# Tables by source and zeros for pads moved out of the node phase, nodes scaled one group later, counting passes spread over the radial steps

## The chip, the core and the metric

The kernel runs on one core of a Trainium2 chip. That core has five engines with a queue each: TensorE (PE, matmuls; its weight loads are PEld), VectorE (DVE), ScalarE (ACT), GpSimd (POOL) and SyncE (SP). Sixteen DMA engines move data; SyncE issues the plain transfers and GpSimd the indirect ones (gathers and scatters of rows by a list of indices). The engines run side by side and meet at semaphores. The metric is the device time of one execution in microseconds (us), as the median of several.

## What is computed

A graph network on 6250 nodes with 256 features and 106250 edges, in two layers. `src` and `dst` are the two ends of each edge; `dst` is sorted.

```python
# layer 0: messages from the source node, weighted by the edge, summed by destination
src = node_in[edge_src]; s0 = src[:, :64]; s1 = src[:, 64:].reshape(-1, 64, 3)
out0 = alpha * (einsum('ei,io->eo', s0 * a0, w_00_0) + inv_sqrt3 * einsum('eim,em,io->eo', s1, a1, w_11_0))
out1 = alpha * (einsum('ei,io,em->eom', s0, w_01_1, a1) + einsum('eim,io->eom', s1 * a0[:, :, None], w_10_1))
h = silu(edge_len_emb @ fc_w1 / sqrt(10)) * SILU_NORM
messages = concatenate([out0, out1], 1) * (h @ fc_w2 / sqrt(64))          # the radial factor
x = layernorm(x + segment_sum(messages, edge_dst) / sqrt(16))
# layer 1: sums over both directions, then a gate
h = batchnorm(x) * gamma + beta
a_in  = segment_sum((h @ W_in + b_in)[src] * iw, dst)
a_out = segment_sum((h @ W_out + b_out)[dst] * ow, src)
xi = concatenate((a_in, a_out), 1) @ W_x2i + b_x2i;  hh = h @ W_h2h
h = new_gate + sigmoid(..) * (h - new_gate);  x = layernorm(x + h)
```

## The kernel before

The program is written by hand, engine by engine. Each engine's order is the order of its block in the code; nothing reorders it. A `Chain` counts an engine's own steps, and `ordered` waits for the step itself before the next one. Nodes lie in NB = 49 blocks of 128; edges in tiles of 128, T = 928 of them with the pads that make each block of nodes start on a pair of tiles. The phases, in order of time:

- **Radial steps** (0 to about 182 us). 104 steps, each for 1024 edges: TensorE multiplies the embeddings (L775), ScalarE applies silu (L592), GpSimd multiplies by the second layer's weights (L478), VectorE sums (L1074, `radial`). Four buffers link them. Into the first 64 steps are woven passes over all edges that count how many go to each of 48 blocks: ScalarE's sign passes by destination (L605, one in each of the first 48 steps) and VectorE's passes by source (L1068, `count_source`, three in four steps). After 64 steps VectorE and TensorE make the tables by destination (L1086 to L1113), then the last 40 steps run.
- **Records** (to 200). VectorE puts together the edge records (L1131 to L1134), SyncE writes them to DRAM (L334). VectorE waits for that write before ScalarE and VectorE clear the sums (L618, L1195).
- **Main loop** (to 1415). SyncE reads the sorted list (L344, 58 rounds of 8 reads) ahead of everybody. GpSimd gathers rows of x (L527, 16 in a round, in four buffers of a group of four tiles each), ScalarE and VectorE make weights and products, TensorE sums them by one-hot matrices (L820, L822), VectorE adds to the sums in SBUF (L1187).
- **Node phase** (to 1548). VectorE first makes the tables by source: which row of the list by source each block starts at, which rows are pads, which block each pair of tiles belongs to (L1241 to L1282, L1311 to L1319), with three small matmuls of TensorE (L831, L856, L860) among the blocks. Meanwhile TensorE turns each block (L837), ScalarE copies it (L648), TensorE multiplies by the weights (L846), VectorE adds x (L1299) and takes statistics (L1301). After seven blocks (a group, BG = 7, there are seven) VectorE gathers the statistics (L1288), ScalarE takes the square root (L640), VectorE the reciprocal (L1292) and scales the seven blocks (L1305). SyncE loads x for a group into one of two buffers (L355), writes the finished rows (L359), and writes 2 x 128 rows of zeros over each of PADN = 104 places in DRAM where pads may lie (L370, 264 KB each, from SBUF).
- **Second loop** (to 2742): rows of the nodes by destination are scattered to the places of the list by source (L561), for which GpSimd waits until all the zeros have landed. Then the third loop (to 4040) sums in both directions, and the last phase makes the gates and the output.

Names of the semaphores: `by_src[...]` are the steps of the tables by source, `node[...]` those of the node phase, `s_x1` counts groups that are scaled, `s_pad_zeros`, `s_pad_rows`, `s_padded` belong to the zeros, `k["sums"]` counts groups of tiles that TensorE has summed.

## Time and profile before

| what | us |
| --- | --- |
| median of 3 runs (4196.39 to 4198.03) | 4196.7 |
| the profiled execution | 4201.9 |
| its span in the profile | 4200.1 |
| first 64 radial steps, tables by destination, last 40 steps end at | 119.6, 131.4, 181.9 |
| main loop ends, first add of the node phase, last scaling ends | 1415.5, 1433.8, 1548.5 |

The profile is of one execution and a little longer than the median. The busy share of an engine over the whole span says little here, since each phase hangs on another engine; the table's times cut the span into stretches, and each is read by itself.

### The profile page before, as it was taken

How to read it: one execution, taken by the hardware profiler on the slowest of the kernel's cores; microseconds unless marked ns; L12 is line 12 of the kernel's file. 1: busy time of each engine (PE TensorE's matmuls, PEld its weight loads, DVE VectorE, ACT ScalarE, POOL GpSimd, SP SyncE). 2: the span in 40 equal slices, each digit the busy share in tenths (PEclk: the TensorE clock that was granted, in tenths of full speed). 3: DMA queues.
4: the chain of work that ended last, by engine and by line, in shares of the span. 5: the costliest groups of instructions: out<-in, count | busy, mean ns of one | idle time of the engine just before them, and what ended most of it. 6: DMA issues, size and time to landing. Idle time of an engine off the chain costs nothing.

```text
span 4200.1 us, 73024 instructions
## 1 busy us (share of the span) xinstructions
PE 3069.1 (73%) x12374; PEld 2299.6 (55%) x12375; DVE 2888.7 (69%) x7343; ACT 1790.1 (43%) x5460; POOL 3005.5 (72%) x3106
## 2 busy tenths in 40 slices
PE   6567777777777677666666666668888888888876
PEld 2255555555555565444554455547777767555532
DVE  8588888999989765555555555556666666565567
ACT  8366666666666423333333333322222222233335
POOL 7577777777777327777777777777777777776654
PEclk9789999999999888788778877889999999999999
DMA  3145554333333592222222222257888878665555
GB/s 107 56 103 109 109 110 106 102 102 103 103 102 102 155 285 102 102 103 102 103 102 102 102 102 103 102 181 244 251 241 248 245 244 247 186 184 169 173 161 201
DMA packets 386340, 614.91 MB, mean 146 GB/s; under 512 B 180498, under 2 KB 206844, under 8 KB 386044
## 3 DMA queue, kind: packets, MB, share of 16 engines
q0 software_dynamic: 133632, 366.51, 28.7%
q1 hardware_dynamic: 252668, 247.96, 19.5%
q8 instruction: 13, 0.21, 0.0%
q14 instruction: 27, 0.22, 0.0%
HBM read 421.83 MB, written 192.40 MB: 146 GB/s over the span
## 4 chain that ended last, share of the span: by engine, by line
PE 24%; issue 21%; POOL 16%; DMA 16%; DVE 11%; ACT 5%; DVEq 4%; ACTq 1%; POOLq 1%; SPq 1%
POOL rows_buf L527 13%; DMA edge_rows<-rows_buf,idx_out 8%; PE ps L946 5%; PE ps L886 4%; PE ps L956 4%; DMA msg<-edge_rows 3%; PE ps L975 3%; DMA rows_buf<-in_x,idx_stage 2%; DMA rows_buf<-x_rows,idx_stage 2%; POOL msg L478 2%; PE ps L871 2%; DVE msg L1335 2%; ACT rows_buf L660 2%; PE ps L820 1%; PE ps L822 1%
## 5 line engine op out<-in xcount | busy, mean ns | idle before, releaser
L527 POOL DMA_INDIRECT rows_buf<-x_rows,idx_stage x928 | 955.8, 1030 | 320.3 <-issue 230.6
L527 POOL DMA_INDIRECT rows_buf<-in_x,idx_stage x928 | 909.6, 980 | 315.5 <-issue 274.0
L561 POOL DMA_INDIRECT edge_rows<-rows_buf,idx_out x928 | 915.6, 987 | 301.6 <-issue 202.2
L820 PE MATMUL ps<-rows_buf,onehot_w 128*128 128x256 f32 x1856 | 578.6, 393 | 361.8 <-ACT onehot_w L634 160.6
L660 ACT ACTIVATE rows_buf<-ps,srt 128x257 f32<-128x257 f32 x928 | 399.5, 476 | 796.7 <-PE ps L886 526.3
L629 ACT ACTIVATE msg<-rows_buf,srt 128x64 f32<-128x64 f32 x2088 | 523.8, 334 | 396.8 <-DMA rows_buf<-in_x,idx_stage 393.5
L690 ACT ACTIVATE onehot_w<-onehot,srt 128x128 f32<-128x128 f32 x928 | 296.4, 390 | 827.8 <-DVE onehot L1451 800.4
L946 PE MATMUL ps<-rows_buf,onehot_w 128*128 128x257 f32 x1856 | 481.5, 405 | 197.8 <-ACT onehot_w L690 154.3
L820 PEld LDWEIGHTS ps<-rows_buf,onehot_w 128*128 128x128 f32 x1856 | 335.6, 190 | 491.0 <-issue 257.5
L886 PE MATMUL ps<-acc,onehot 128*128 x1856 | 578.5, 468 | 4.3 <-ACT rows_buf L660 4.3
L822 PE MATMUL ps<-msg,onehot 128*128 128x256 f32 x1856 | 554.8, 380 | 0.0
L946 PEld LDWEIGHTS ps<-rows_buf,onehot_w 128*128 128x128 f32 x1856 | 356.4, 199 | 298.1 <-DVE acc L1441 180.1
L871 PE MATMUL ps<-ident,loc_stage 128*128 128x128 f32 x928 | 180.5, 327 | 403.7 <-DVE loc_stage L1326 403.4
L886 PEld LDWEIGHTS ps<-acc,onehot 128*128 128x128 f32 x1856 | 426.0, 241 | 75.1 <-issue 5.1
L956 PE MATMUL ps<-msg,wbig 128*128 128x257 f32 x1856 | 439.8, 385 | 2.3 <-DVE acc L1446 2.0
L871 PEld LDWEIGHTS ps<-ident,loc_stage 128*128 128x128 f32 x928 | 119.3, 160 | 497.3 <-DVE loc_stage L1326 486.9
L956 PEld LDWEIGHTS ps<-msg,wbig 128*128 128x128 f32 x1856 | 356.8, 193 | 62.4 <-DVE acc L1446 8.3
L822 PEld LDWEIGHTS ps<-msg,onehot 128*128 128x128 f32 x1856 | 354.0, 191 | 50.2
L1364 DVE COPY rows_buf<-srt 128x4 f32 (+1 forms) x232 | 40.0, 173 | 436.3 <-DMA edge_rows<-rows_buf,idx_out 436.1
L1187 DVE TENSOR_TENSOR acc<-acc,ps 128x512 f32 x468 | 316.8, 677 | 4.9 <-PE ps L822 4.4
L634 ACT ACTIVATE onehot_w<-onehot,srt 128x128 f32<-128x128 f32 x928 | 292.8, 386 | 6.8 <-DVE onehot L1208 6.8
L1218 DVE TENSOR_TENSOR prod<-rows_buf,srt 128x192 f32<-128x192 f32 x928 | 271.1, 354 | 5.7
(245 smaller groups left out, 4173.4 us busy)
## 6 DMA issues: line engine op xcount, KB each, us to landing
msg<-edge_rows SPq DMA_DIRECT2D x232, 516.0 KB, 3.8
edge_rows<-prod SPq DMA_DIRECT2D x104, 258.0 KB, 7.9
gate_parts<-msg SPq DMA_DIRECT2D x49, 512.0 KB, 2.9
srt<-gate_parts SPq DMA_DIRECT2D x49, 512.0 KB, 6.0
rows_buf<-in_x,idx_stage POOLq DMA_INDIRECT x928
edge_rows<-rows_buf,idx_out POOLq DMA_INDIRECT x928
rows_buf<-x_rows,idx_stage POOLq DMA_INDIRECT x928
srt<-rec_list SPq DMA_DIRECT2D x464, 8.0 KB
```

What stands on the lines that cost most here:

```text
L527: pool.indirect_dma_start(out=rows_buf[:, U * r + u, 0:width], out_offset=None, in_=table, in_offset=bass.IndirectOffsetOnAxis(ap=idx_stag ...
L561: pool.indirect_dma_start(out=rows_dram, out_offset=bass.IndirectOffsetOnAxis(ap=idx_out[:, r, u:u + 1], axis=0), in_=rows_buf[:, U * r + ...
L629: nc.scalar.activation(msg[:, r % 2, u, MUL * (m + 1):MUL * (m + 2)], rows_buf[:, U * r + u, 0:MUL], ACT.Copy, scale=cm)
L660: nc.scalar.activation(rows_buf[:, U * r + u, 0:XD], ps[2 + u][:, 0:XD], ACT.Copy, scale=w).then_inc(o["ready"], 1)
L690: ins = nc.scalar.activation(onehot_w[:, r % 2, u, :], onehot[:, r % 2, u, :], ACT.Copy, scale=w)
L820: pe.matmul(bank[:, 0:D], onehot_w[:, r % 2, u, :], rows_buf[:, U * r + u, 0:D], start=u % 2 == 0, stop=False, skip_group_check=True)
L822: ins = pe.matmul(bank[:, D:2 * D], onehot[:, r % 2, u, :], msg[:, r % 2, u, :], start=False, stop=u % 2 == 1, skip_group_check=True)
L871: ins = pe.transpose(ps[r % 2][:, P * u:P * u + P], loc_stage[:, r % 2, u:u + 1].to_broadcast([P, P]), ident[:, :])
L886: pe.matmul(ps[2 + u][:, 0:XD], onehot[:, r % 2, u, :], acc[:, bass.ds(AD * blocks[2 * r + u // 2], XD)], start=True, stop=True).then_inc( ...
L946: ins = pe.matmul(bank[:, 0:XD], onehot_w[:, r % 2, u, :], rows_buf[:, U * r + u, 0:XD], start=u % 2 == 0, stop=u % 2 == 1, skip_group_che ...
L956: ins = pe.matmul(bank[:, 0:XD], hot_out[:, n % 2, u, :], out_ring[n % 3][:, XR * u:XR * u + XD], start=u % 2 == 0, stop=u % 2 == 1, skip_ ...
L1187: V.tensor_tensor(to, to, ps[pair][:, :], ALU.add).then_inc(k0["added"], 1)
```

## The change

1. ScalarE's 48 sign passes are spread over 64 radial steps (six in eight steps instead of eight in eight). VectorE's 48 counting passes by source are spread over 96 steps (two in four instead of three in four): 32 before the tables by destination, 16 after them.
2. The tables by source are made by VectorE and TensorE right behind the records; their results wait in `wbig`'s unused part (`block_src_0`) and in a tile of their own (`pad_rows`). The node weights lie denser in `wbig` (`w_node`) for that.
3. The zeros are put into DRAM once (`zero_dram`) in the first microseconds, and SyncE copies them from there to the 104 places, two after each round of the main loop, once it has read the list.
4. Four passes of VectorE over the fields of the sorted list become seven simpler ones of GpSimd (`source_fields`), behind the first block of the node phase.
5. In the node phase, group i is scaled after the second block of group i + 1, and ScalarE takes its square root after the second copy of group i + 1.

```diff
-SIGN_STEPS = 6
+SIGN_STEPS = 8
+SIGNS_PER = 6
...
+        zero_dram = nc.dram_tensor("zero_rows", [2 * P, XR], F32, kind="Internal").ap()
...
             sp.dma_start(behind, zeros[:, 0:(T - T0) * FD]).then_inc(s_zeroed, 16)
+            sp.dma_start(zero_dram.rearrange("(p j) f -> p (j f)", j=2), pad_zeros).then_inc(s_pad_zeros, 16)
...
+            sp.wait_ge(s_pad_zeros, 16)
+            sp.wait_ge(s_pad_rows, 1)
+            with sp.Fori(0, PADN // 2) as k:
+                wait_here(loops["l0"]["sums"], R + 1 + R * k)
+                sp.load(start_regs[0:2], pad_rows[0:1, bass.ds(2 * k, 2)])
+                for n in range(2):
+                    at_row = sp.snap(start_regs[n], min_val=0, max_val=SPARE + 2 * P * (NB - 1))
+                    sp.dma_start(rows_dram[bass.ds(at_row, 2 * P), :].rearrange("(p j) f -> p (j f)", j=2),
+                                 zero_dram.rearrange("(p j) f -> p (j f)", j=2)).then_inc(s_padded, 16)
...
             for i in range(NG):
-                pads(2 * i)
-                if 2 * i + 1 < PADN // (2 * R):
-                    pads(2 * i + 1)
                 sp.wait_ge(s_x1, i + 1)
...
+            own.ordered(nc.gpsimd.memset(pad_zeros, 0.0))
             own.ordered(nc.gpsimd.memset(zeros, 0.0))
...
+            def source_fields():
+                f = [srt[:, 0:T, n] for n in range(FD)]
+                pool.wait_ge(by_src["keys"], 2)
+                own.step(nc.gpsimd.tensor_scalar(f[SRCL], f[SLOC], float(P), None, ALU.is_lt))
+                own.ordered(nc.gpsimd.tensor_scalar(f[VALID], f[SLOC], 0.0, None, ALU.is_ge))
+                own.ordered(nc.gpsimd.tensor_tensor(f[VALID], f[VALID], f[SRCL], ALU.mult))
+                own.ordered(nc.gpsimd.tensor_scalar(f[SRCL], f[KEY], -float(P), None, ALU.mult))
+                own.step(nc.gpsimd.tensor_tensor(f[SRCL], f[SRCL], f[DIN], ALU.add))
+                own.ordered(nc.gpsimd.tensor_scalar(f[KEY], f[KEY], -float(NB), None, ALU.add))
+                own.ordered(nc.gpsimd.tensor_tensor(f[KEY], f[KEY], f[VALID], ALU.mult))
+                pool.sem_inc(by_src["valid"], 1)
...
                 nc.gpsimd.memset(acc_v[:, b, XD:AD], 0.0).then_inc(node["ones"], 1)
+                if b == 0:
+                    source_fields()
...
-                own.loop(i, 8)
+                own.loop(i, SIGNS_PER)
...
-                if b % BG == BG - 1:
-                    deviations(node["var"], b // BG + 1, node["sd"])
+                if b % BG == 1 and b > BG:
+                    deviations(node["var"], b // BG, node["sd"])
+            deviations(node["var"], NG, node["sd"])
...
-            with dve.Fori(0, TABLE_STEP * 2) as i:
-                own.loop(i, 3)
+            def radial_steps(i, base, trips):
+                own.loop(i - base, 2)
                 for n in range(4):
                     radial(4 * i + n, n)
-                    if n < 3:
-                        count_source(3 * i + n)
+                    if n % 2 == 0:
+                        count_source(2 * i + n // 2)
...
-            with dve.Fori(TABLE_STEP * 2, STEPS // 4) as i:
+            with dve.Fori(TABLE_STEP * 2, (NB - 1) // 2) as i:
+                radial_steps(i, TABLE_STEP * 2, (NB - 1) // 2 - TABLE_STEP * 2)
+            with dve.Fori((NB - 1) // 2, STEPS // 4) as i:
                 for n in range(4):
                     radial(4 * i + n, n)
...
+            def normalise(i):
+                dve.wait_ge(node["sd"], i + 1)
+                own.ordered(V.reciprocal(rstd[:, :], rstd[:, :]))
                 for j in range(BG):
+                    own.step(V.tensor_scalar(acc_v[:, BG * i + j, 0:D], xin[i % 2][:, j, :], mv[:, j, 0:1],
+                                             rstd[:, j:j + 1], ALU.subtract, ALU.mult))
...
                     own.step(V.bn_stats(stats[:, j, :], xg[:, j, :]))
+                    if i and j == 1:
+                        normalise(i - 1)
                 own.settle()
-                normalise(node["var"], node["sd"], i + 1)
```

The order of instructions on VectorE where a group of the node phase ends, before (`mv` are mean and variance, `rstd` the reciprocal deviations, `rows_buf` the loaded x):

```order
L1299 TENSOR_TENSOR rows_buf<-rows_buf,ps 128x256
L1301 BN_STATS stats<-rows_buf 128x6
L1288 BN_AGGR mv<-stats 128x2 x7
L1292 RECIPROCAL rstd<-rstd 128x7
L1305 TENSOR_SCALAR acc<-rows_buf,mv,rstd 128x256 x7
L1299 TENSOR_TENSOR rows_buf<-rows_buf,ps 128x256
```

and now:

```order
L1331 BN_AGGR mv<-stats 128x2 x7
L1324 TENSOR_TENSOR rows_buf<-rows_buf,ps 128x256
L1326 BN_STATS stats<-rows_buf 128x6
L1324 TENSOR_TENSOR rows_buf<-rows_buf,ps 128x256
L1326 BN_STATS stats<-rows_buf 128x6
L1312 RECIPROCAL rstd<-rstd 128x7
L1314 TENSOR_SCALAR acc<-rows_buf,mv,rstd 128x256 x7
L1324 TENSOR_TENSOR rows_buf<-rows_buf,ps 128x256
```

Two adds of the next group now stand ahead of the reciprocal and the scaling.

SyncE's queue between the reads of the list and the loads of nodes, before (`edge_rows` is the list by source in DRAM, `prod` the zeros in SBUF); eight such writes follow each load of the registers:

```order
L340 COMPARE_AND_BRANCH
L355 DMA rows_buf<-in_x 128x7x256 x2
L367 TENSOR_LOAD start_dst
L369 ISA
L370 DMA edge_rows<-prod 128x516
```

and now:

```order
L360 ISA
L360 TENSOR_LOAD pad_rows
L362 ISA
L363 DMA edge_rows<-zero_rows 16x4128
L362 ISA
L363 DMA edge_rows<-zero_rows 16x4128
L358 REGISTER_ALU
L358 COMPARE_AND_BRANCH
L370 DMA rows_buf<-in_x 128x7x256 x3
L374 DMA x_rows<-acc 128x7x257
```

The writes of zeros have become a loop of 52 rounds with a wait in each (L360), ahead of the loads of nodes; they read DRAM in 16 pieces of 4128 words, where before they read 128 rows of 516 words from SBUF.

ScalarE's loop over the first radial steps, its last steps and its end, before (`msg` is the silu, `acc<-acc,half_row` the sign pass):

```order
L592 ACTIVATE msg<-ps 128x512
L605 ISA
L605 ACTIVATE acc<-acc,half_row 128x832
L590 REGISTER_ALU
L591 REGISTER_ALU
L592 ACTIVATE msg<-ps 128x512
L605 ISA
L605 ACTIVATE acc<-acc,half_row 128x832
L596 REGISTER_ALU
L596 COMPARE_AND_BRANCH
```

and now:

```order
L608 ACTIVATE msg<-ps 128x512
L622 ISA
L622 ACTIVATE acc<-acc,half_row 128x832
L606 REGISTER_ALU
L607 REGISTER_ALU
L608 ACTIVATE msg<-ps 128x512
L606 REGISTER_ALU
L607 REGISTER_ALU
L608 ACTIVATE msg<-ps 128x512
L612 REGISTER_ALU
L612 COMPARE_AND_BRANCH
```

Steps 7 and 8 of each trip have no sign pass any more; there are eight trips instead of six.

## Rows read from the trace of the kernel before

**Rows 1.** The page: the chain of work that ended last, by line.
```profile
POOL rows_buf L527 13%; DMA edge_rows<-rows_buf,idx_out 8%; PE ps L946 5%; PE ps L886 4%; PE ps L956 4%; DMA msg<-edge_rows 3%; PE ps L975 3%; DMA rows_buf<-in_x,idx_stage 2%; DMA rows_buf<-x_rows,idx_stage 2%; POOL msg L478 2%; PE ps L871 2%; DVE msg L1335 2%; ACT rows_buf L660 2%; PE ps L820 1%; PE ps L822 1%
```

**Rows 2.** Stretches: busy us (instructions) by engine, granted clock, DMA share, GB/s.
```profile
15.40:119.60 104.20, 67.87 (x120) 20.12 (x118) 91.70 (x161) 84.25 (x162) 79.96 (x63) 0.92 0.25 77
...
222.10:1415.50 1193.40, 868.51 (x3712) 689.57 (x3712) 1069.49 (x3074) 792.70 (x3007) 900.14 (x919) 0.99 0.41 104
1415.50:1433.80 18.30, 5.70 (x35) 5.26 (x34) 16.05 (x29) 2.34 (x4) 5.52 (x13) 0.80 0.62 203
1433.80:1548.50 114.70, 83.22 (x560) 79.27 (x560) 64.42 (x207) 28.55 (x53) 15.59 (x90) 0.80 0.97 293
```

**Rows 3.** ScalarE in order: start us, us, line, tiles, shape, count.
```profile
22.07 0.61 ACT L592 ACTIVATE msg<-ps 128x512 f32<-128x512 f32 x1
...
23.52 0.61 ACT L592 ACTIVATE msg<-ps 128x512 f32<-128x512 f32 x1
...
26.41 0.60 ACT L592 ACTIVATE msg<-ps 128x512 f32<-128x512 f32 x1
```

**Rows 4.** VectorE in order, end of the first 64 radial steps.
```profile
105.96 1.41 DVE L1074 TENSOR_REDUCE acc<-msg 128x512 f32 x2 [0.24 <-DVE acc L1068]
...
112.45 1.41 DVE L1074 TENSOR_REDUCE acc<-msg 128x512 f32 x2 [0.24 <-DVE acc L1068]
```

**Rows 5.** GpSimd in order, the last 40 radial steps.
```profile
133.09 17.23 POOL L478 TENSOR_TENSOR msg<-msg,fc_row 128x512 f32<-128x512 f32 x14 [0.44 <-ACT msg L592]
```

**Rows 6.** TensorE in order, its wait for the third embeddings.
```profile
35.47 3.69 PE L775 MATMUL ps<-prod,rows_buf 128*128 128x512 f32 x8 [2.92 <-DMA rows_buf<-in_emb]
```

**Rows 7.** VectorE in order, behind the writing of the records.
```profile
200.46 0.50 DVE L1161 TENSOR_SCALAR wbig<-wbig 128x128 f32<-128x128 f32 x3 [10.55 <-DMA rec_list<-acc]
```

**Rows 8.** VectorE in order: table work, and the fourth group of nodes.
```profile
1423.39 0.18 DVE L1251 TENSOR_SCALAR msg<-ps 128x49 int32<-128x49 f32 x1
...
1426.72 1.82 DVE L1275 SCALAR_TENSOR_TENSOR srt<-srt 128x928 f32<-128x928 f32 x1
...
1481.43 0.42 DVE L1299 TENSOR_TENSOR rows_buf<-rows_buf,ps 128x256 f32<-128x256 f32 x1
...
1488.62 0.42 DVE L1299 TENSOR_TENSOR rows_buf<-rows_buf,ps 128x256 f32<-128x256 f32 x1 [0.34 <-PE ps L846]
...
1490.89 2.35 DVE L1305 TENSOR_SCALAR acc<-rows_buf,mv,rstd 128x256 f32<-128x256 f32 x7
1495.27 0.42 DVE L1299 TENSOR_TENSOR rows_buf<-rows_buf,ps 128x256 f32<-128x256 f32 x1 [2.03 <-PE ps L846]
```

**Rows 9.** VectorE in order, the first adds of groups 6 and 7.
```profile
1515.49 0.42 DVE L1299 TENSOR_TENSOR rows_buf<-rows_buf,ps 128x256 f32<-128x256 f32 x1 [8.50 <-DMA rows_buf<-in_x]
...
1535.21 0.42 DVE L1299 TENSOR_TENSOR rows_buf<-rows_buf,ps 128x256 f32<-128x256 f32 x1 [5.09 <-DMA rows_buf<-in_x]
```

**Rows 10.** Line 355 (loads of nodes): issue to landing, shortest, median, longest.
```profile
DMA to landing us min/median/max: 5.0/13.5/14.6
```

**Rows 11.** DMA issues of 1448 to 1449: count, size, us to landing.
```profile
x_rows<-acc SPq DMA_DIRECT2D x1, 899.5 KB, 10.6
rows_buf<-in_x SPq DMA_DIRECT2D x1, 896.0 KB, 5.9
```

**Rows 12.** SyncE's queue in order, the last reads of the list.
```profile
599.98 77.24 SPq L344 DMA_DIRECT2D srt<-rec_list  x77
```

**Rows 13.** GpSimd's gathers from 800 to 1200: busy us, mean ns.
```profile
L527 POOL DMA_INDIRECT rows_buf<-in_x,idx_stage x313 | 304.4, 973 | 95.3 <-issue 91.7 <-PE ps L822 3.7
```

**Rows 14.** The same from 2900 to 3300, beside loads on SyncE's queue.
```profile
L527 POOL DMA_INDIRECT rows_buf<-x_rows,idx_stage x296 | 310.5, 1049 | 90.2 <-issue 68.6 <-DVE idx_stage L1174 18.0 <-PE ps L946 3.7
```

**Rows 15.** The DMA issues from 2900 to 3300.
```profile
msg<-edge_rows SPq DMA_DIRECT2D x113, 516.0 KB, 3.9
```

**Rows 16.** GpSimd in order, the last gather of the main loop.
```profile
1405.16 0.95 POOL L527 DMA_INDIRECT rows_buf<-in_x,idx_stage  x1 [0.30 <-issue]
```

**Rows 17.** TensorE in order, the last matmuls of the main loop.
```profile
1414.92 0.59 PE L822 MATMUL ps<-msg,onehot 128*128 128x256 f32 x2
```

176 lines of the change are left out of this document (78 added, 98 removed).

## The prediction

> **What bounds the kernel now.** I read the chain of waits first, then the stretches, then each engine's instructions in order of time where an edit falls. The chain names GpSimd's gathers (L527) ahead of everything else, so the two long loops, which the change leaves alone, hang on GpSimd [rows 1]. The stretches [rows 2] are the map. The radial phase has no idle engine: in 104.2 us VectorE is busy 91.7 and ScalarE 84.3. The main loop is GpSimd issuing gathers. Then come 18.3 us from its end to the first add of the node phase, with TensorE busy 5.7 of them, and 114.7 us of node phase in which no engine is busy over 83.2 us, while the DMA engines are busy 0.97 of the time at 293 GB/s. So the node phase is bound by waits and by transfers. Two things are to be seen in it: a group of seven blocks ends in a stretch in which the next one cannot go on (2.03 us idle ahead of the add at 1495.27, [rows 8]), and late groups wait for their load (8.50 and 5.09 us, [rows 9]).
>
> **First 64 radial steps: -12.5 us.** Before, VectorE is the bound: four steps take 112.45 - 105.96 = 6.49 us [rows 4], with three counting passes. Two sums in a row take 1.41, or 0.71 each, so a step with a pass takes (6.49 - 0.71)/3 = 1.93. With two passes in four steps: 2 x 1.93 + 2 x 0.71 = 5.28, or 10.6 per eight. ScalarE, before: 1.45 per step with a sign pass, and 2.89 over the step with the table load [rows 3], that is 1.44 more for the load. With six passes in eight steps: 6 x 1.45 + 2 x 0.60 (the activation alone, [rows 3]) + 1.44 = 11.3 us. GpSimd's product takes 17.23/14 = 1.23 [rows 5], or 9.8 per eight. ScalarE is now latest: 8 x 11.3 = 90.6 us, where the path was 104.2 [rows 2], so -13.6. Its two extra table loads are in that sum. Against it, the embeddings for step 16 come at 35.5, behind all other early loads in SyncE's queue [rows 6]; a ScalarE that is 13% faster would want them 1 to 2 us earlier than they come, and the new write of zeros (264 KB) stands ahead of them. I give back 1.1 us. Bounds -14.5 to 0 (rival D). The added clearing of 516 words on GpSimd, ahead of the first load, costs 0.5 us (between 0 and the 1.23 us of a product of 512 words).
>
> **Last 40 radial steps: +2.0 us.** Passes are now in 32 of them. VectorE's 5.28 per four steps against GpSimd's 4 x 1.23 = 4.92 makes 8 x 0.36 = 2.9 us; four buffers let GpSimd be ahead, and the last eight steps have no pass, so part is made up. Bounds 0 to 3.
>
> **The tables by source, behind the records: 0.** VectorE is idle 10.55 us there, until the records' write has landed [rows 7]. What moves there took 1426.72 - 1423.39 = 3.3 us on VectorE [rows 8]; with the two small passes that stood between groups and three exchanges with TensorE I put it at 8 to 9 us. It is covered by 1.5 to 2.5 us. If it is longer, ScalarE's clearing of the sums behind it is late by the excess, 1 to 1. TensorE's three matmuls stand behind its fold matmuls, which are done before the records are.
>
> **Zeros for the pads, written during the main loop: +5 us.** SyncE reads the list until 677 [rows 12]. By then (677 - 222)/20.4, or 22 rounds of the main loop are over (one round has 16 gathers, each of 973 ns and 305 ns idle, [rows 13]), so its new loop finds 23 of 52 waits already met and issues 46 writes at once, 12 MB. At the 293 GB/s that the DMA engines moved when saturated [rows 2], and with the 104 GB/s of the gathers beside them, that is about 65 us of saturation, or 50 gathers. The nearest row: gathers beside loads of 516 KB each [rows 15] took 1049 ns, those alone 973 [rows 13, 14]. So 50 x 0.076 = 4 us, and 1 us for the 29 later pairs. A longer landing alone costs nothing: the last gather is issued at 1406.1 and its group's last matmul ends at 1415.5 [rows 16, 17], 9.4 us later, while GpSimd comes back to the buffer after 15.3 us (three groups), so 5.9 us are free. Bounds 0 and 41 (rival A).
>
> **The node phase: -47.3 us.** The first add was at 1433.8; only three passes over the keys stay ahead of it, and they were done at 1423.4, when the table work began [rows 8]. With the clearing of a bank first, the first add comes at 1424.1. TensorE now has no table matmul among the blocks. First group: 7.2 us from first to last add when two blocks are ready [rows 8], 8.9 with a cold TensorE and the step to the next. In every later group VectorE does two adds (2.1 us), then scales the group before (2.35 us of scaling, [rows 8], 0.4 for the square root's signal and the reciprocal): 4.85 us in. Only then can SyncE load the group after next, into the buffer just freed. Landing takes 5.9 us when a write of rows goes out beside it [rows 11] and 5.0 at best [rows 10], so that group's add comes 10.75 us after this one's. VectorE's own work is 7.2 + 2.75 + 0.4 = 10.3 us. So the load now ends last, by a little. Sum: 1424.1 + 8.9 + 11.0 (second group) + 4 x 10.75 + 14.2 (last group with its own scaling: 7.2 + 2.75 + 2.27 + 2.35, less 0.4) = 1501.2, against 1548.5. What it replaces are groups of 13.84 us (1481.43 to 1495.27, [rows 8]) and the waits of [rows 9]. GpSimd's seven passes over the fields take at most 7 x 1.23 x 928/512 = 15.6 us and delay only the write of the first group, not its load, which is issued ahead. Bounds: -50 (VectorE's own pace) to -37 (landing in 8 us).
>
> **Start of the second loop: -0.7 us.** GpSimd no longer waits for the last zeros; its first scatter came 1.9 us after its data, of which some is issue. Bounds 0 and -1.9.
>
> Sum: 0.5 - 12.5 + 2.0 + 0 + 5.0 - 47.3 - 0.7 = -53.0 us. The profiled execution took 4201.9 us (span 4200.1); the median of the runs is 4196.7, 5.2 less, and I take the same difference off it: **4143.7 us**.
>
> **Rivals.**
> A. *The burst stops the gathers.* If the 46 writes at 677 go ahead of the gathers instead of beside them, the loop stands for 46 x 0.90 us (264 KB at 293 GB/s) = 41 us: 4144 - 5 + 41 = 4180. The new write has 16 pieces of 16.5 KB, so each DMA engine holds one long piece. Against it: beside pieces of 2 KB the gathers lose 8% only [rows 14, 15]. The Trainium skill ("DMA: Bandwidth & Descriptors", "Queues, rings and completion order") says that a DMA engine alternates between queues and drains a whole packet of one before it turns to the next. No row here shows such long pieces. Chance 0.08.
> B. *The loads of nodes land late.* Of the seven, the median took 13.5 us [rows 10]. I put that down to the zeros around them, which are gone; the one that took 5.9 had only the write of rows beside it [rows 11]. If it is that write that slows them, each of five loads comes 7.6 us later: +38, 4182. Chance 0.07.
> C. *The zeros are never hidden*: each of the 104 adds its 0.90 us to GpSimd's loop, two in every round: 94 us instead of 5, 4233, slower than before. It decides from (53 + 5)/104 = 0.56 us per write on. For it: GpSimd's loop is on the path throughout [rows 1]. Against it: gathers of 1049 instead of 973 ns beside other transfers [rows 13, 14]. Chance 0.03.
> D. *The radial phase does not gain*: another engine or the ring of four buffers holds the step at 1.62 us, since each product waits for an activation and each activation for a sum: +12.5, 4156. Chance 0.12.
> E. *All covers hold*: zeros cost nothing, the last steps nothing, nodes go at VectorE's pace: 4144 - 5 - 2 - 2.5 = 4134. Chance 0.15.
>
> **How the numbers follow.** Forecast 0.55, its own range 4136 to 4152. With D and E the cases hold 0.82 between 4130 and 4160; the upper end goes to 4168 for an intermediate price of the burst or of the landing (half of A or B, and both bounds of the node phase). 0.2%, or 8.4 us, is about what can be told from no change. Only C is slower (0.03); I give 0.02 to no change (A and B together with D), 0.95 to faster.
>
> **What would show it.** The radial stretch up to the tables about 92 us with ScalarE never idle; VectorE at 5.3 us per four steps after them. The idle time behind the records 1 to 3 us instead of 10.55. From 665 on a stretch of saturated DMA with gathers over 1 us each, and a stretch before and after it as now. In the node phase an add that opens a group waits up to 1 us for its load, groups are 10 to 11 us apart, and the phase with its lead is 85 us instead of 133. It would be wrong if loads of nodes take over 8 us to land, if GpSimd's gathers pause after 665, or if ScalarE waits in the radial steps.

## The result and the profile after

The changed kernel is faster. In five runs of each on one chip its median is 4171.6 us (4162.8 to 4174.4), that of the kernel before 4198.0. The ratio is 0.9920, with a 95% interval of 0.9908 to 0.9933: 34 us less (28 to 39) where 53 were forecast. The two medians alone are 26 us apart (0.9937): two of the five runs of before took 4209 and 4212 us, and the ratio counts them. Against the median of 4196.7 from which the forecast was made, 0.9920 is 4163 us, 19 above the forecast. That is inside the widest range of the prediction (up to 4168) and outside the forecast's own (4136 to 4152). The profiled executions took 4162.8 and 4201.9 us, 39 us apart.

I cut both profiles at the same seven events: the start of VectorE's clearing of the sums, its last add of the main loop, its first add and its last scaling of the node phase, GpSimd's first and last scatter, its last gather. The last add of the main loop counts by the start of its last instruction, 1418.7 and 1410.5. By these cuts the second loop's last scatter starts at 2758.3 before, later than the rough end of that phase in the list of phases.

| Stage (us) | before | after | moved by | forecast |
|---|---|---|---|---|
| start to the clearing of the sums | 213.4 | 202.1 | -11.3 | -10.0 |
| main loop | 1205.3 | 1208.4 | +3.1 | +5.0 |
| last add to first node add | 15.1 | 5.3 | -9.8 | together |
| node phase | 114.3 | 86.7 | -27.6 | -47.3 |
| to the first scatter | 13.2 | 12.3 | -0.9 | -0.7 |
| second loop | 1197.0 | 1187.2 | -9.8 | 0 |
| third loop | 1276.1 | 1295.1 | +19.0 | 0 |
| last gather to the end | 165.7 | 163.9 | -1.8 | 0 |
| sum | 4200.1 | 4161.0 | -39.1 | -53.0 |

Two things stand out. The node phase gave 10 us less than forecast, and two loops of which the change touches no line moved by 10 and 19 us in opposite directions.

The stretches after, in the order of [rows 2] (up to the tables, main loop, up to the first node add, node phase; busy us and instructions of PE, PEld, DVE, ACT, POOL, then granted clock, DMA share, GB/s):

```profile
15.40:108.48 93.08, 65.77 (x123) 19.93 (x121) 75.21 (x129) 85.49 (x164) 79.43 (x64) 0.94 0.29 90
211.00:1407.96 1196.96, 870.88 (x3712) 691.73 (x3712) 1065.49 (x3074) 792.62 (x3007) 904.45 (x919) 0.99 0.46 127
1407.96:1415.75 7.79, 4.46 (x25) 4.27 (x26) 6.75 (x9) 1.46 (x3) 3.05 (x6) 0.78 0.71 236
1415.75:1502.93 87.18, 66.65 (x566) 64.98 (x564) 69.27 (x203) 29.91 (x55) 42.60 (x103) 0.94 0.39 117
```

The tables begin 11.1 us earlier. The lead is 7.8 us instead of 18.3. The node phase moves 117 GB/s instead of 293, so it is no longer bound by transfers, and GpSimd is busy in it for 42.6 us instead of 15.6.

ScalarE in order in the radial steps, with its one wait (this answers to [rows 3, 6]):

```profile
33.77 0.62 ACT L608 ACTIVATE msg<-ps 128x512 f32<-128x512 f32 x1
38.26 1.28 ACT L608 ACT_TABLE_LOAD   x1 [3.88 <-PE ps L793]
```

VectorE in order: two pairs of radial sums among the counting passes behind the tables, 5.03 us and four radial steps apart ([rows 4] has such pairs in the first steps), and the end of the tables by source (to [rows 7]):

```profile
126.59 1.28 DVE L1091 TENSOR_REDUCE acc<-msg 128x512 f32 x2 [0.24 <-DVE acc L1085]
...
131.62 1.28 DVE L1091 TENSOR_REDUCE acc<-msg 128x512 f32 x2 [0.24 <-DVE acc L1085]
...
185.03 0.63 DVE L1193 TENSOR_SCALAR wbig<-ps 1x464 int32<-1x464 f32 x1 [1.85 <-PE ps L837]
189.39 0.50 DVE L1220 TENSOR_SCALAR wbig<-wbig 128x128 f32<-128x128 f32 x3 [3.73 <-DMA rec_list<-acc]
```

The idle time that the records' writing left went from 10.55 to 3.73 us: the table work fits under it.

SyncE's queue in order (to [rows 12]), then GpSimd's gathers of the stretch from 620 to 740:

```profile
600.09 60.17 SPq L348 DMA_DIRECT2D srt<-rec_list  x62
662.95 95.70 SPq L363 DMA_DIRECT2D edge_rows<-zero_rows  x54
```

```profile
L531 POOL DMA_INDIRECT rows_buf<-in_x,idx_stage x92 | 93.1, 1012 | 28.0 <-issue 27.4 <-PE ps L850 0.3 <-DVE idx_stage L1233 0.3
```

Fifty-four copies in 96 us, and the gathers beside them take 1012 ns; in the same stretch of the kernel before they took 978. GpSimd never stops for them.

The heart of the matter is the start of the node phase. VectorE in order of time, with the first scaling (L1314, seven in one row) and the adds of the second group behind it (L1324):

```profile
1426.64 0.18 DVE L1312 RECIPROCAL rstd<-rstd 128x7 f32<-128x7 f32 x1
1426.86 9.80 DVE L1314 TENSOR_SCALAR acc<-rows_buf,mv,rstd 128x256 f32<-128x256 f32 x7
1436.81 0.42 DVE L1324 TENSOR_TENSOR rows_buf<-rows_buf,ps 128x256 f32<-128x256 f32 x1
...
1439.52 0.42 DVE L1324 TENSOR_TENSOR rows_buf<-rows_buf,ps 128x256 f32<-128x256 f32 x1 [0.82 <-PE ps L871]
...
1442.08 0.42 DVE L1324 TENSOR_TENSOR rows_buf<-rows_buf,ps 128x256 f32<-128x256 f32 x1 [1.57 <-PE ps L871]
```

GpSimd in order over the same time:

```profile
1415.67 4.43 POOL L552 TENSOR_SCALAR srt<-srt 128x928 f32<-128x928 f32 x1 [1.32 <-DVEq L1307]
1419.97 4.41 POOL L553 TENSOR_SCALAR srt<-srt 128x928 f32<-128x928 f32 x1
1424.46 1.91 POOL L554 TENSOR_TENSOR srt<-srt 128x928 f32<-128x928 f32 x1
1426.46 4.37 POOL L555 TENSOR_SCALAR srt<-srt 128x928 f32<-128x928 f32 x1
1430.91 3.44 POOL L556 TENSOR_TENSOR srt<-srt 128x928 f32<-128x928 f32 x1
1434.32 4.39 POOL L557 TENSOR_SCALAR srt<-srt 128x928 f32<-128x928 f32 x1
1438.79 3.53 POOL L558 TENSOR_TENSOR srt<-srt 128x928 f32<-128x928 f32 x1
```

Seven scalings took 9.80 us where they took 2.35 before [rows 8], and three of GpSimd's passes lie beside them. A narrower look at 1431.5 to 1434.3 shows one scaling by itself:

```profile
1430.90 3.60 DVE L1314 TENSOR_SCALAR acc<-rows_buf,mv,rstd 128x256 f32<-128x256 f32 x1
```

It took 3.60 us, beside the two-operand pass L556 of 3.44 us: it started when that pass did and ended when it was over. Beside the passes with a scalar (L555, L557) three took 1.63, 1.93 and 1.92 us, and three got through in 0.40. TensorE had nothing to do meanwhile, and its clock fell. Two stretches of after, columns as above:

```profile
1427.00:1436.00 9.00, 2.09 (x19) 1.85 (x18) 9.00 (x6) 1.17 (x2) 8.92 (x3) 0.77 0.00 0
1436.00:1443.00 7.00, 5.57 (x30) 5.60 (x31) 3.88 (x10) 0.95 (x2) 6.76 (x6) 0.56 0.39 131
```

It was busy 2.09 of 9 us, and behind that the granted clock is 0.56, near the lower of its two levels (1.2 of 2.4 GHz). The chain that ended last has TensorE's eight matmuls of a block (L871) ahead of that and in it:

```profile
1422.08 0.91 PE ps L871 x8
...
1437.43 2.05 PE ps L871 x8
...
1440.34 1.71 PE ps L871 x8
```

They take about twice as long, and this is why the adds there waited 0.82 and 1.57 us. VectorE's adds, which read PSUM, took their usual 0.42 us in the same time. GpSimd's passes took 26.5 us together; the prediction had 15.6 as their most.

For the second loop, all scatters before and after (line, count, shortest, median and longest ns, first and last start):

```profile
L561 POOL DMA_INDIRECT edge_rows<-rows_buf,idx_out x928: 967/971/1678, 1561.3 to 2758.3; - x186
```

```profile
L577 POOL DMA_INDIRECT edge_rows<-rows_buf,idx_out x928: 956/960/1677, 1514.8 to 2702.0; - x186
```

For the third loop, the page's groups of gathers before and after (busy us, mean ns, idle before):

```profile
L527 POOL DMA_INDIRECT rows_buf<-x_rows,idx_stage x928 | 955.8, 1030 | 320.3 <-issue 230.6
```

```profile
L531 POOL DMA_INDIRECT rows_buf<-x_rows,idx_stage x928 | 970.8, 1046 | 324.2 <-issue 229.0
```

Every scatter became 11 ns shorter, which is 10 us in 928. The gathers of the third loop cost 15.0 us more of GpSimd's time. What a longer one looks like is seen with GpSimd's gathers and VectorE's compares (L1468, L1483) in order of time, after:

```profile
3115.89 0.69 DVE L1468 TENSOR_TENSOR onehot<-srt,iota_row 128x512 f32<-128x512 f32 x1
3116.04 1.36 POOL L531 DMA_INDIRECT rows_buf<-x_rows,idx_stage  x1 [0.30 <-DVE idx_stage L1233]
...
3117.41 0.69 DVE L1483 TENSOR_TENSOR wbig<-msg,iota_row 128x512 f32<-128x512 f32 x1
3117.70 1.21 POOL L531 DMA_INDIRECT rows_buf<-x_rows,idx_stage  x1 [0.30 <-issue]
...
3120.79 0.95 POOL L531 DMA_INDIRECT rows_buf<-x_rows,idx_stage  x1 [0.30 <-issue]
3121.04 0.69 DVE L1483 TENSOR_TENSOR wbig<-msg,iota_row 128x512 f32<-128x512 f32 x1 [0.46 <-DMA msg<-edge_rows]
```

The two gathers that start while a compare is running take 1.36 and 1.21 us; the one that a compare meets later on takes the usual 0.95. The stretch from 2900 to 3300 bears this out: every gather of over 1.1 us starts under a compare of VectorE, 97 of 296 before and 108 of 293 after, and none takes more than 1.47 us. A quarter of those that start under a compare are still short (0.94 to 1.07 us).

### The profile page after: what moved, and what is told of

Same layout as the page of the kernel before. It is cut to its first block, busy times and chain, and to the rows that moved or that the text cites. A ratio compares the mean times of both kernels' runs of the same rounds, so it can differ in the third digit from the quotient of the medians.

```text
span 4161.0 us, 73340 instructions
## 1 busy us (share of the span) xinstructions
PE 3078.7 (74%) x12374; PEld 2316.1 (56%) x12375; DVE 2883.0 (69%) x7339; ACT 1791.2 (43%) x5462; POOL 3039.4 (73%) x3112
## 4 chain that ended last, share of the span: by engine, by line
PE 24%; issue 21%; POOL 18%; DMA 16%; DVE 11%; ACT 5%; DVEq 3%; ACTq 1%; POOLq 1%; SPq 0%
POOL rows_buf L531 14%; DMA edge_rows<-rows_buf,idx_out 7%; PE ps L963 6%; PE ps L903 4%; PE ps L973 4%; PE ps L992 3%; DMA rows_buf<-x_rows,idx_stage 3%; DMA rows_buf<-in_x,idx_stage 2%; DMA msg<-edge_rows 2%; POOL msg L482 2%; POOL edge_rows L577 2%; PE ps L888 2%; PE ps L848 1%; ACT rows_buf L678 1%; PE ps L850 1%
## 5 line engine op out<-in xcount | busy, mean ns | idle before, releaser
L531 POOL DMA_INDIRECT rows_buf<-x_rows,idx_stage x928 | 970.8, 1046 | 324.2 <-issue 229.0
L577 POOL DMA_INDIRECT edge_rows<-rows_buf,idx_out x928 | 905.5, 976 | 300.6 <-issue 216.4
L963 PE MATMUL ps<-rows_buf,onehot_w 128*128 128x257 f32 x1856 | 492.4, 411 | 201.2 <-ACT onehot_w L708 120.7
L888 PE MATMUL ps<-ident,loc_stage 128*128 128x128 f32 x928 | 191.9, 344 | 379.4 <-DVE loc_stage L1343 378.9
L888 PEld LDWEIGHTS ps<-ident,loc_stage 128*128 128x128 f32 x928 | 130.0, 171 | 467.6 <-DVE loc_stage L1343 456.2
```

Source lines behind the costliest of these rows:

```text
L531: pool.indirect_dma_start(out=rows_buf[:, U * r + u, 0:width], out_offset=None, in_=table, in_offset=bass.IndirectOffsetOnAxis(ap=idx_stag ...
L577: pool.indirect_dma_start(out=rows_dram, out_offset=bass.IndirectOffsetOnAxis(ap=idx_out[:, r, u:u + 1], axis=0), in_=rows_buf[:, U * r + ...
L888: ins = pe.transpose(ps[r % 2][:, P * u:P * u + P], loc_stage[:, r % 2, u:u + 1].to_broadcast([P, P]), ident[:, :])
L963: ins = pe.matmul(bank[:, 0:XD], onehot_w[:, r % 2, u, :], rows_buf[:, U * r + u, 0:XD], start=u % 2 == 0, stop=u % 2 == 1, skip_group_che ...
```

## The experiments

Ratios are to the kernel before on the same chip. Stages are those of the table above, from each kernel's own profile. The profiles come from several chips, on which the kernel before has medians of 4193 to 4206 us, so a few us of a long stage between two kernels say nothing.

**The changed kernel again.** No edit.

> The changed kernel itself, once more, beside its variants. Theory (the third loop's 17 us and the second loop's 10 us of difference between the two profiles vary from execution to execution): the time from the first scatter to the clearing of the sums is 1171 to 1181 us here whatever it was in the first profile, the third loop's own time moves by 5 to 15 us the other way or not at all, and timed runs spread over some 12 us. Rival (they are lasting properties of the change): second loop 1171 us and third loop with the end 1459 us again, within 2 us each.

4163.2 us, ratio 0.9926 (0.9912 to 0.9939). Second loop 1185.8, third 1300.7, node phase 87.3. The two loops are within 1.4 and 5.6 us of where they were, and far from where they are before: lasting properties of this kernel, not chance.

**GpSimd's passes spread.**

```diff
-                if b == 0:
-                    source_fields()
+                if b == 0 or b % BG == 5 and BG < b < 6 * BG:
+                    next(fields)
```

> The changed kernel with GpSimd's seven passes over the fields spread: two behind block 0, then one behind blocks 12, 19, 26, 33 and 40, so none is at work while VectorE scales a group. Theory (the passes hold up the scaling: GpSimd's 26.6 us of passes lie beside the first scaling, whose seven instructions took 9.80 us instead of 2.35): the first scaling takes 2.4 us, the second group about 11 us instead of 20.5, every first scatter and with it the end comes 9 to 10 us earlier, 4162.8 - 9.5 = 4153 in a profile. Rival (the first scaling is slow by itself, for instance since its code or its rows come late, or because group 1 waits for TensorE): scaling stays near 9.8 us and the time stays within 2 us of the changed kernel. Second rival (GpSimd's passes slow whatever VectorE does beside them, so spreading only spreads the loss): adds and sums of later groups lengthen, the groups that hold a pass take 11 + 1 to 2 us, and the gain is under 4 us.

4157.8 us, ratio 0.9921 (0.9907 to 0.9934). The node phase took 82.4 us instead of 86.7. VectorE in order, three of its scalings:

```profile
1425.42 2.49 DVE L1321 TENSOR_SCALAR acc<-rows_buf,mv,rstd 128x256 f32<-128x256 f32 x7
...
1436.37 2.51 DVE L1321 TENSOR_SCALAR acc<-rows_buf,mv,rstd 128x256 f32<-128x256 f32 x7
...
1447.71 5.62 DVE L1321 TENSOR_SCALAR acc<-rows_buf,mv,rstd 128x256 f32<-128x256 f32 x7
```

GpSimd in order, the pass that met the third of them:

```profile
1449.72 3.47 POOL L559 TENSOR_TENSOR srt<-srt 128x928 f32<-128x928 f32 x1
```

The first scaling is back at 2.5 us, so it was not slow by itself. The gain is 4.3 and not 9.5 us, since one pass slipped under another scaling: that one ended at 1453.33, just as the pass did (1453.19). Here too VectorE's scaling waited until a two-operand pass was over. The pass was not lengthened: in the three edits together, below, where none meets a scaling, such passes take 3.60 and 3.64 us. The second rival falls: groups with a pass but no meeting stay 10.9 to 11.3 us long.

**The zeros' copies back in the node phase** (16 ahead of each group's next load, as in the old order, still from DRAM to DRAM).

> The changed kernel with the 104 writes of zeros put back among the groups of the node phase (16 ahead of each group's load, as before the change), still from the zeros in DRAM. Theory: the main loop wins back the 3.0 us that it lost (1205.8 us from VectorE's clearing of the sums to the last adds, against 1202.8 before), while node loads land in 14 us instead of 6 and the groups take 14 us and more: the node phase grows by 25 to 40 us and the time by 22 to 37, about 4190 to 4200. Rival (the writes were hidden before too, and the groups' period comes from the scaling's place alone): node phase grows by under 5 us and the time stays within 3 us. The second loop is read as well: if it takes 1197 us again, as before the change, instead of 1187, its 10 us come from the writes that stand ahead of it.

4195.3 us, ratio 1.0008 (0.9996 to 1.0020). Main loop 1203.8 us, node phase 123.5, second loop 1185.3, third 1294.3. VectorE's waits in the node phase, the stretch, and its DMA issues with their median landing:

```profile
DVE rows_buf L1325 <- DMA rows_buf<-in_x: 36.7, 4, 11.0
```

```profile
1411.00:1535.00 124.00, 75.86 (x567) 73.97 (x565) 68.95 (x203) 30.00 (x55) 42.15 (x103) 0.80 0.90 280
x_rows<-acc SPq DMA_DIRECT2D x6, 899.5 KB, 14.6
rows_buf<-in_x SPq DMA_DIRECT2D x5, 896.0 KB, 12.2
```

The node phase grew by 36.8 us, and VectorE waited 36.7 us for loads. So moving the zeros out is the largest part of the whole change, and it costs 4.6 us of main loop. The five loads issued among the zeros land in 12.2 us (median; 5.8 in the changed kernel), the writes of rows in 14.6. The long loops did not move, so the zeros are not their cause. One more thing is to be seen here: lead and node phase together take 128.9 us, and 129.4 before. With the DMA engines busy 0.90 of the time, neither the tables moved out nor the later scaling gains anything; they pay only once the zeros are gone.

**Each group scaled at its own end**, as in the old order.

```diff
-                    if i and j == 1:
-                        normalise(i - 1)
...
                 dve.sem_inc(node["var"], 1)
+                normalise(i)
```

> The changed kernel with each group scaled at its own end, as before the change, everything else changed. Theory: each of six groups loses the wait for the square root (0.4 us), the overlap of TensorE's next blocks with the scaling and the earlier load, so 2 to 3 us a group from group 2 on; but the first scaling now begins near 1426 too, and still meets GpSimd's passes. Node phase 10 to 17 us longer, time 4173 to 4180. Rival (the load of the group after next sets the period, so where the scaling stands does not matter): the load is issued at the end of a group instead of 4.85 us into the next one, and waits less, so the phase changes by under 4 us either way.

4178.1 us, ratio 0.9959 (0.9946 to 0.9973). Node phase 97.9 us against 86.7 and 87.3, with the first scaling at 10.07 us here too. The order of the scaling is worth 11 us.

**The zeros' tensor behind all others.** `zero_dram` is declared after `part_dram`.

> The changed kernel with the tensor of zeros declared behind all other DRAM tensors, so that the edges' rows and the gates' parts lie at the addresses that they had before the change (it stood ahead of them and moved them by 264,192 bytes). Every profile with the change so far has a second loop of 1185 to 1187 us and a third of 1292 to 1305, against 1197 and 1276 before, whether the zeros are written in the main loop or in the node phase, and the pairs of edge rows land in 4.9 us instead of 3.8. Theory (the place of the rows in DRAM does both): second loop back to 1196 to 1198, third to 1274 to 1280, landing 3.8 us, time 5 to 12 us less than the changed kernel. Rival (something else of the change does it, such as the place of tiles in SBUF): both loops as in the changed kernel, time within 3 us of it.

4165.4 us, ratio 0.9929 (0.9915 to 0.9942); second loop 1185.6, third 1299.2. Theory fallen: addresses in DRAM do nothing here.

**The new tile behind all others** (`pad_rows` after `fc2_row`).

> The changed kernel with the new tile of the pads' places declared behind all other tiles, so that the tiles behind it lie in SBUF where they lay before the change. Theory (the place in DRAM decides): no difference, second loop 1186, third 1292 to 1305, time within 3 us of the changed kernel. Rival (the place of tiles in SBUF decides): second loop 1197, third 1276, time 5 to 12 us less.

4164.1 us, ratio 0.9924 (0.9911 to 0.9938); second loop 1188.4, third 1305.2. Not the place in SBUF either.

**The radial steps alone**, on the kernel before.

> The kernel before with nothing but the counting passes spread over the radial steps. Theory: tables by destination begin 11 us earlier, as in the changed kernel's profile (119.5 to 108.5), nothing of it is lost later, so the clearing of the sums comes at 202 instead of 213 and the time is 11 us less, ratio 0.9974; second loop 1197 and third 1276 as before, since no tensor moves. Rival (an earlier start of the main loop is lost again in the long loops, and their 10 and 17 us come from when they start, not from an address): second loop 1187 and third 1290 or more, time within 4 us of before.

4197.7 us, ratio 1.0007 (0.9998 to 1.0016). The clearing came at 202.1, the full 11.3 us earlier. The third loop took 1300.7 us, 24.6 more than in the profile of before. The second loop stayed at 1198.0. So one part of the change, which ends at 180 us, brings the whole loss of the third loop, and no tensor has moved in it. The theory's 11 us did not come, and of the rival only the third loop and the time did. A stage whose code is the same moved too: the node phase took 107.9 us, where three profiles of before have 113.4 to 114.3.

**The zeros spread evenly.**

```diff
-            with sp.Fori(0, PADN // 2) as k:
-                wait_here(loops["l0"]["sums"], R + 1 + R * k)
+            with sp.Fori(0, PADN // 4) as k:
+                wait_here(loops["l0"]["sums"], R * 26 + 1 + R * k)
```

> The changed kernel with the zeros' copies spread evenly: four after each round of the main loop from the 26th on, instead of 46 at once near 665 us and two a round after that. Theory (the burst saturates the DMA engines for some 100 us, gathers beside it take 1010 ns instead of 975 over 120 us, which is the 3 us that the main loop lost): the main loop takes 1205 instead of 1208 us, no gather row above 985 ns over 100 us, time 2 to 3 us less. Rival (each copy costs GpSimd's gathers the same whenever it runs): main loop 1208 as in the changed kernel, no gain.

4176.5 us, ratio 0.9961 (0.9947 to 0.9974). Main loop 1218.0 us, ten more than with the burst. GpSimd's gathers from 760 to 1400, here and in the changed kernel (two a round in that stretch):

```profile
L531 POOL DMA_INDIRECT rows_buf<-in_x,idx_stage x491 | 491.8, 1002 | 149.6 <-issue 143.5 <-PE ps L850 4.3 <-DVE idx_stage L1233 1.8
```

```profile
L531 POOL DMA_INDIRECT rows_buf<-in_x,idx_stage x499 | 487.1, 976 | 152.0 <-issue 146.8 <-PE ps L850 4.9 <-DVE idx_stage L1233 0.3
```

My theory and its rival are both wrong. Two copies a round cost nothing (975 ns in the kernel without any in the loop), four cost 26 ns per gather or 14 us in all, and the burst of 46 costs under 5. Why four together are dearer than 46 is open.

**The kernel before, twice more.**

> The kernel before, profiled again. In its first profile the third loop took 1276.1 us from the last scatter to the last gather with a mean gather of 1030 ns; in nine profiles of other kernels, one of which differs from it only in the radial steps, it took 1292 to 1305 with 1046 to 1053 ns, and the second loop is 1197 to 1198 in these two and 1185 to 1188 in the kernels with the whole change. Theory (how many gathers of the third loop meet one of VectorE's compares is a matter of the execution, and the first profile was a lucky one): third loop 1285 to 1305 here with a mean gather over 1038 ns, the second loop 1197 again, since its scatters' shortest duration (967 ns, with the change 956) belongs to the code. Rival (the fast third loop belongs to the code before): 1276 within 3 us and 1030 ns again, and spreading the counting passes alone costs it 20 us.

> The kernel before once more, for the spread of its stages between executions. Theory: third loop anywhere between 1276 and 1305, second 1197 within 1 us, main loop within 5 us. Rival: all three as in its first profile, within 3 us.

One run of each: 4206.4 and 4210.4 us, on a chip where the kernel before has a median of 4206.3. Third loop 1279.8 and 1282.0 us, gathers 1025 and 1030 ns; second loop 1198.5 and 1199.5; main loop 1203.4 and 1203.3. The theory of a lucky first profile falls: all three are under 1285, and all profiles of changed kernels are at 1292 or more. The rivals' bounds of 3 us were too narrow (1276.1, 1279.8 and 1282.0), but the quick third loop belongs to the old code. What I had taken for a sign of it, the median landing of the pairs of rows (3.9 and then 4.9 us), does not: it was 5.0 in the first of these.

What all changed kernels share shows in VectorE's waits. From 2800 to 3500, the kernel before and the radial steps alone (total us, times, longest):

```profile
DVE onehot L1451 <- issue: 87.7, 33, 2.7
```

```profile
DVE onehot L1457 <- issue: 76.8, 32, 2.4
```

Once a round VectorE issues nothing, for 2.66 us on average before and 2.40 after. In that pause it goes back to the start of its loop and loads the 20 block numbers of the next round. Both are the same instructions in the two kernels; their place in VectorE's code differs. Hence the next run.

**VectorE's code moved by 18 instructions**, on the kernel before.

```diff
+            for _ in range(18):
+                own.ordered(V.memset(cnt_src[:, 63:64], 0.0))
             with dve.Fori(TABLE_STEP * 2, STEPS // 4) as i:
```

> The kernel before with 18 clearings of one unused column (cnt_src, column 63) put ahead of the last radial steps on VectorE. They do nothing but stand there: about 1 to 3 us of VectorE's slack in the last 40 radial steps, and all of VectorE's later code stands 18 instructions further on, as in the kernel with the radial steps alone changed. Once a round, where the third loop goes back to its start, VectorE issues nothing for 2.66 us in three profiles of the kernel before (87.7 us in 33 rounds) and for 2.40 us (76.8 in 32) in every profile of a kernel that has a change. Theory (where VectorE's code lies sets that pause, the pause sets which gathers of GpSimd meet VectorE's compares of 128x512, and that makes the third loop slower): pause 2.40 us, third loop 1292 to 1305 instead of 1276 to 1282 with a mean gather of 1046 to 1053 ns instead of 1025 to 1030, second loop 1197 to 1199 as before since GpSimd's code has not moved, time 12 to 22 us over the kernel before, ratio 1.003 to 1.005. Rival (the third loop depends on something else that all changed kernels share, such as when the phases ahead of it end, and the pause is only a sign of it): third loop 1276 to 1282, time within 4 us of before.

4209.8 us, ratio 1.0028 (1.0017 to 1.0039), 12 us slower by instructions that do nothing and that stand before 140 us. Third loop 1295.4 us, second 1195.7; the clearing of the sums came at 212.8, so nothing was lost up to there. The node phase took 108.4 us, 5 to 6 less than in the three profiles of before, as with the radial steps alone; why is open. Its waits of VectorE in the same stretch, its group of gathers, and its scatters:

```profile
DVE onehot L1453 <- issue: 77.1, 32, 2.4
```

```profile
L527 POOL DMA_INDIRECT rows_buf<-x_rows,idx_stage x928 | 972.8, 1048 | 322.6 <-issue 224.2
```

```profile
L561 POOL DMA_INDIRECT edge_rows<-rows_buf,idx_out x928: 967/971/1686, 1551.2 to 2746.9; - x186
```

Pause, gathers and third loop are those of the changed kernel; the scatters are those of before. So 16 us of the third loop (1295.4 less 1279.3, the mean of three profiles of before) come from where VectorE's code lies, and the changed kernel, whose code there is moved by 16 instructions, has 1295.1 and 1300.7. From 2900 to 3300, 118 of 290 gathers take over 1.1 us here, where 97 of 296 did before. That the pause decides which gathers meet a compare fits the rows, but no run sets the pause alone, and one shift was tried. The Trainium skill ("Runtime: NRT & Kernel Launch", "Instruction fetch mechanics") says that a taken branch whose target lies outside the window of code at hand must fetch that page first. This would be a reason why the place of a loop can matter. No run here shows it: the trace has the pause, not a fetch, and the shorter pause goes with the slower loop.

**Three edits together**: the passes one block later (behind blocks 13, 20, 27, 34, 41), the embeddings of steps 16 to 23 ahead of the weights, and the zeros in pairs behind each reading of the list.

```diff
+            with sp.Fori(LEAD, ROUNDS) as i:
+                read_list(i)
+                sp.load(start_regs[0:2], pad_rows[0:1, bass.ds(2 * (i - LEAD), 2)])
```

> The changed kernel with three edits: GpSimd's passes over the fields behind block 0 (two) and then behind blocks 13, 20, 27, 34 and 41, one block later than in the first trial, in which one pass still met a scaling (5.62 us instead of 2.5); the embeddings of steps 16 to 23 ahead of the weights in SyncE's queue; the zeros' copies two at a time behind each reading of the list from the 7th on, so one pair every 8 us up to 665 us instead of 46 copies at once. Theory: clearing of the sums at 198 to 199 instead of 202 (ScalarE's wait of 3.88 us ahead of step 16 gone, less what the later weights cost), main loop 1205 instead of 1208 us (pairs were free at two a round; at two per 8 us they may not be), node phase 78 to 79 instead of 82.4 and 86.7: 4 + 3 + 8 = 15 us less than the changed kernel, profile near 4148 to 4152. Rival on the copies (what counts is the bytes moved beside the gathers while SyncE is reading, as with four a round, where the main loop took 1218): main loop 1212 to 1218, gathers 1000 ns between 300 and 650 us, and the sum of the three edits is 5 us or less. Rival on the embeddings (another wait, that of VectorE for its own passes, is right behind): clearing at 201 to 202.

4164.1 us beside a before of 4206.3: ratio 0.9901 (0.9888 to 0.9915), the lowest of all, against 0.9920 (0.9908 to 0.9933) and 0.9926 (0.9912 to 0.9939) for the changed kernel on other chips. The intervals touch, so it is the stages that show the gain, and of the 15 us expected only the node phase's 8 came: 78.5 us, all scalings at 2.35 to 2.51. The main loop took 1209.0 us (gathers of 992 ns from 260 to 650, where they took 980 in the changed kernel and 987 in the kernel before), so pairs every 8 us are no cheaper than the burst. The clearing came at 202.3: ScalarE's wait only moved by eight steps, since the weights now stand ahead of the next embeddings:

```profile
49.49 1.28 ACT L617 ACT_TABLE_LOAD   x1 [3.79 <-PE ps L802]
```

## Why the prediction missed its time and where it held

The time came out less below the old one than forecast because one term, the node phase, was 10 us too large, and because an assumption on the long loops was wrong by 9 us net. Smaller misses went the other way. That the time still lies in the widest range is luck: its upper end was there for a dearer burst or slower loads, and neither came (the burst cost what was forecast, the loads landed in 5.8 us).

- **First 64 radial steps** (-12.5, and +0.5 for the clearing): the tables began 11.1 us earlier, where 12.0 were forecast. The wait for the embeddings of step 16 was foreseen as 1.1 us and is 3.88. "ScalarE never idle" was wrong, and a wait of ScalarE was one of the prediction's own signs of being wrong. Rival D, no gain at all, did not come.
- **Last 40 steps** (+2.0): 0. The four buffers made up all of the passes' excess, 5.03 us per four steps against GpSimd's 4.92, so the last radial sum kept the 11.1 us (181.9 and 170.8).
- **Tables by source** (0): held. 3.73 us of cover are left, a little more than the 1 to 3 forecast.
- **Zeros** (+5): held; 4.6 us by the kernel with the zeros back in the node phase, +3.1 in the two profiles. The gathers took 1012 ns beside the burst and 976 outside it. Rivals A and C did not come: in the 120 us around the burst GpSimd issued 92 gathers (94 before), and was idle 28.0 us in all, its usual 0.3 us per gather.
- **Node phase** (-47.3): -37.4. The lead fell as worked out, and groups are 10.95 us apart against 10.75. The step that failed is the sentence that GpSimd's seven passes "delay only the write of the first group". They took 26.5 us, which I had scaled from a product on other shapes, and they held up the first scaling for 7.4 us, after which VectorE's adds waited 0.82 and 1.57 us for TensorE. With the passes out of the way the phase is 8.2 us shorter, so this step explains 8 of the 10 us; of the other 2, the longer period is 0.8 (4 x 0.2). The Trainium skill ("GPSIMD Engine Reference", "8. Key points") says that GpSimd shares its SBUF interfaces with VectorE and contends with VectorE's instructions in a 2-port mode or with two SBUF inputs. The adds, which have one operand in PSUM, are not held up in these rows, as that rule has it. The scaling has one tensor in SBUF and is held up; that it runs in a 2-port mode no row shows. I should have asked, for each pass given to GpSimd, which instructions of VectorE lie beside it.
- The range's end "landing in 8 us" and rival B rested on the load ending last. It never decided: VectorE waits once for a load, 0.22 us, and the loads land in 5.8 us. What sets the 10.95 us is VectorE with its waits of 0.34 us for TensorE's blocks. The period was right for the wrong reason.
- **Start of the second loop** (-0.7): -0.9.
- **The assumption** "the two long loops, which the change leaves alone" failed. Their source lines are unchanged, their time is not: -9.8 and +19.0 us, a net loss of 9 us. For the third loop the runs show the cause, the place of VectorE's code, for about 16 us; the other 3 of the 19 are that the first profile of before was the quickest of three. For the second, each scatter is about 11 ns shorter in every kernel in which GpSimd's code has changed (its code ahead of the scatters is 7 instructions longer there) and in none in which it hasn't, among them the one with VectorE's code moved. That points to the place of GpSimd's own code, but was not tried by itself.

Together, measured less forecast: -1.3 up to the clearing of the sums, -1.9 in the main loop, +9.9 in the node phase with its lead, -0.2 ahead of the second loop, -9.8 and +19.0 in the long loops, -1.8 at the end. That is +13.9, the difference of 53.0 and 39.1 us.

The runs also price the parts, each by what its absence costs the changed kernel. Zeros out of the node phase: 37 us of node phase less 4.6 of main loop. Scaling a group later: 11 us. Tables by source: the 9.8 us of lead, which they share with the four passes given to GpSimd (no run takes them back alone); those cost back 8. These prices do not add up to the 37.4 us of lead and node phase, since the parts need each other: without the zeros' move the rest gained nothing there. Radial steps: 11 us early, but all of it lost again in this build, since the radial steps alone brought nothing. Against the kernel with 18 idle instructions and nothing else (1.0028), the radial steps alone (1.0007), which move VectorE's later code by 19, are 0.2% faster, as their 11 us say. The 5 to 6 us that both of these have less in the node phase may be in the changed kernel's 27.6 too; no run tells.

## What to carry to other kernels

Before handing an elementwise pass to GpSimd, list what VectorE runs in the same window: its scalings from SBUF to SBUF waited for the pass, its adds from PSUM didn't; put the pass between them and measure its own duration. In a kernel with loops of many rounds, compare stages whose code did not change as well, and run a version with idle instructions in front: here 18 of them moved the time by 0.28%, as much as scaling a group later was worth. And when many transfers have to be hidden behind gathers, try their grouping on the chip: 2 a round, 4 a round and 46 at once moved the same bytes, and 4 a round were the dearest.

## What the runs showed of the hardware

- Seven scalings of 128x256 took 9.80 us beside GpSimd's passes of 3.4 to 4.4 us, and 2.35 to 2.51 alone. A two-operand pass kept a scaling out for its whole length (3.60 us beside 3.44); of six beside passes with a scalar, three took 1.63 to 1.93 us and three 0.40.
- GpSimd's own rates differ by operation and operands: 128x928 with a scalar took 4.4 us; two-operand passes took 1.91 to 3.64.
- A gather that starts under one of VectorE's compares of 128x512 from SBUF mostly takes 1.2 to 1.47 us to issue; one that does not takes 0.95.
- The place of VectorE's code is a cost of its own: 18 idle instructions ahead made its pause of a round 2.40 us instead of 2.66 and the third loop 16 us longer. GpSimd's shortest scatter is 967 ns in the kernels with its old code and 954 to 957 with the new; the cause of that is not shown.
- Copies from DRAM to DRAM of 258 KB beside gathers: 14 us for 104 in fours, about 5 in a burst and pairs.
- TensorE, busy 2.09 of 9 us, had a granted clock of 0.56 in the 7 us behind that, and its eight matmuls of a block took 2.05 and 1.71 us instead of 0.9.
